# The last stage of a two-layer cross-attention kernel: three steps moved from VectorE to ScalarE, and another order of VectorE's turn

## The chip, the cores and the metric

The kernel runs on one core of a Trainium2 chip. Its engines work in parallel, each through its own list of instructions in order, and wait for one another on semaphores: TensorE (PE in the rows; PEld is its weight load), VectorE (DVE), ScalarE (ACT), GpSimd (POOL) and SyncE (SP), which issues the transfers. The metric is the device time of one execution in microseconds.

## The reference

Two layers run over 32 sequences of 56 tokens with 256 features: a cross-attention and a mixture of experts, then a cross-attention with 8-bit fake quantisation and a dense feed-forward layer with 4-bit fake quantisation. The change lies in the last stage, which computes the end of the third part and the whole of the fourth:

```python
out = _qdq(o) @ _qdq(wp).T + bp          # end of the quantised cross-attention
x = x + out
xn = (x - mean(x)) / sqrt(var(x) + 1e-5)
x_q = clip(round(xn / s1), -8, 7) * s1   # values of fake_quant
h = x_q @ W1_q.T + b1_q
h_q = clip(round(relu(h) / s2), 0, 15) * s2
x = x + h_q @ W2_q.T + b2_q
```

`_qdq(o)` scales each row by its largest magnitude over 127, rounds, and clips to -127 and 127.

## The kernel before

The 1792 tokens are 16 tiles of 112 rows (`TT`). Most of the run goes to the stages ahead; the last one, `final_phase`, first quantises and turns the weights and then goes through the tiles. A tile's steps, in the order of its data:

- GpSimd `bias_o` adds biases to the attention's output `ot` and to the row of `xs`.
- VectorE `quantise_o` (L2270 to L2276) finds the row's scale, multiplies and adds `MAGIC` (which rounds), subtracts it again and clamps above, clamps below, and writes float16 `oq`.
- TensorE `turn_o` transposes `oq`; ScalarE `take_o` copies the result out of PSUM; TensorE `project` multiplies by `wp`.
- VectorE `residual` (L2284 to L2289) adds the product to the row of `xs` and takes mean and variance; GpSimd `rstd` (L2185) raises the variance to -1/2, and L2190 prepares `xr`.
- VectorE `quantise_x` (L2297 to L2300) normalises, rounds, clamps above, clamps below, and writes float16 `xq`.
- TensorE `turn_x`, ScalarE `take_x`, TensorE `layer1` (L2371), ScalarE `relu` (L2222, eight pieces of `hb`).
- VectorE `quantise_h` (L2304, L2306) rounds and clamps `hb` into `hq`; TensorE `layer2` (L2380); VectorE `finish` (L2313) adds `xr`; SyncE stores.

The order of the work is written out by hand. `pipeline` (L82) gives an engine a list of steps with distances: in turn n each step handles tile n plus its distance. TensorE's list is turn_x 0, project 1, layer1 0, turn_o 2, layer2 -1; ScalarE's is take_x 0, relu 0, take_o 2; GpSimd's is rstd 1, bias_o 3; SyncE's is load 3, store -1. Turns 3 to 12 run in a loop, two at a time; the others are written out. `hb`, `xn`, `xq`, `ob` and `hq` have one buffer each, so a step that writes one waits for the step that last read it: relu waits for `hq_ready` of the tile before (L2218).

Of the kernel before, what the change touches and what calls it, by code (L numbers as in the profile page):

```python
# [9 lines left out]
ALU = mybir.AluOpType  # L10
ACT = mybir.ActivationFunctionType
# [46 lines left out]
def wait(eng, sem, value):  # L58

    if isinstance(value, int) and value <= 0:  # L60
        return
    eng.wait_ge(sem, value)
# [41 lines left out]
def passed(eng, gate):  # L104

    eng.sem_inc(gate, 1)
# [1981 lines left out]
def final_phase(nc, g, io):  # L2088

    with phase(nc) as (ctx, a):  # L2090
# [14 lines left out]
        mx = a.sb("f_mx", [128, 2])  # L2105
        ma = a.sb("f_ma", [128, 2])
        ot = a.sb("f_ot", [TT, 2, H])
        ob = a.sb("f_ob", [TT, H])
        am = a.sb("f_am", [TT, 2, 2])
        oq = a.sb("f_oq", [TT, 2, H], F16)  # L2110
        oT = a.sb("f_oT", [128, KC, TT], F16)
# [19 lines left out]
        o_in = [a.sem(f"f_o_in{i}") for i in range(2)]  # L2131
        out_done = [a.sem(f"f_out{i}") for i in range(2)]
        at = {}
        names = ("dve max_ready max_all wT_done wT_hi w16_done w16_taken oq_ready oT_done oT_taken y_done "
                 "var rstd xq_ready xT_done xT_taken h_done hq_ready z_done out_ready "
                 "prep ob_ready xr_ready xb_ready relu_done quant_o resid quant_x quant_h")
        s = {n: a.sem("f_" + n) for n in names.split()}
        block = ctx.enter_context(nc.Block())

        S1, S2, SW1, SW2, RS1, RW1, RW2, P1, P2, R1, R2, KAP, RS2 = range(13)  # L2140
# [4 lines left out]
        @block.sync  # L2145
        def _(sp):
            sp.dma_start(wp[:], io.wp.rearrange("(c p) n -> p c n", p=128)).then_inc(w_in, 16)
            sp.dma_start(w1[:], io.W1.rearrange("(c p) n -> p c n", p=128)).then_inc(w_in, 16)
            sp.dma_start(w2[:], io.W2.rearrange("(c p) n -> p c n", p=128)).then_inc(w_in, 16)
            with nc.allow_non_contiguous_dma(reason="1024 values"):  # L2150
                sp.dma_start(b1[:], io.b1.rearrange("(c p) -> p c", p=128)).then_inc(w_in, 16)
            for n, v in enumerate((io.bkv[H:2 * H], io.bp, io.b2)):
                sp.dma_start(rows[:, n], v.rearrange("(a n) -> a n", a=1).to_broadcast([TT, H])).then_inc(w_in, 16)  # L2153
            for n, v in enumerate((io.s1, io.s2)):
                sp.dma_start(col(n), v.rearrange("(a n) -> a n", a=1).to_broadcast([128, 1])).then_inc(w_in, 16)

            def load(t, k, _):

                wait(sp, s["oq_ready"], t - 1)
                sp.dma_start(ot[:, k], io.o1[ds(t * TT, TT), :]).then_inc(o_in[k], 16)  # L2160

            def store(t, k, _):
                sp.wait_ge(s["out_ready"], t + 1)
                sp.dma_start(io.out[ds(t * TT, TT), :], yt[:, k]).then_inc(out_done[k], 16)

            pipeline(sp, NT, [(load, 3), (store, -1)])
            for k in range(2):
                sp.wait_ge(out_done[k], 16 * (NT // 2))

        @block.gpsimd  # L2170
        def _(pool):
            pool.wait_ge(s["max_ready"], 2)
            nc.gpsimd.partition_all_reduce(ma[:], mx[:], 128, bass.bass_isa.ReduceOp.max).then_inc(s["max_all"], 1)
            pool.wait_ge(s["prep"], 1)

            def bias_o(t, k, half):

                pool.wait_ge(o_in[k], 16 * half + 16)
                nc.gpsimd.tensor_tensor(ot[:, k], ot[:, k], rows[:, 0], ALU.add).then_inc(s["ob_ready"], 1)  # L2179
                xrow = g.xs[:, ds(t, 1), :].rearrange("p a n -> p (a n)")  # L2180
                nc.gpsimd.tensor_tensor(xrow, xrow, rows[:, 1], ALU.add).then_inc(s["xr_ready"], 1)

            def rstd(t, k, _):
                pool.wait_ge(s["var"], t + 1)
                nc.gpsimd.tensor_tensor(rs[:], ve[:], g.mhalf[0:TT, 0:1], ALU.pow).then_inc(s["rstd"], 1)  # L2185


                wait(pool, s["out_ready"], t - 1)
                xrow = g.xs[:, ds(t, 1), :].rearrange("p a n -> p (a n)")
                nc.gpsimd.tensor_tensor(xr[:, k], xrow, rows[:, 2], ALU.add).then_inc(s["xb_ready"], 1)  # L2190

            pipeline(pool, NT, [(rstd, 1), (bias_o, 3)])

        @block.scalar
        def _(act):
            for c in range(KC):
                act.wait_ge(s["wT_done"], c + 1)
                nc.scalar.activation(wpT[:, 0, c], p0[c][:, 0:H], ACT.Copy, scale=WS).then_inc(s["wT_hi"], 1)
            for n in range(4):
                act.wait_ge(s["w16_done"], n + 1)  # L2200
                if n < 2:
                    out, src = w1T[:, n], p16[:]
                else:
                    out, src = w2T[:, 4 * (n - 2):4 * (n - 2) + 4].rearrange("p f n -> p (f n)"), p16[:]
                nc.scalar.activation(out, src, ACT.Copy).then_inc(s["w16_taken"], 1)

            def take_o(t, k, _):
                act.wait_ge(s["oT_done"], t + 1)
                nc.scalar.activation(oT[:], pO, ACT.Copy).then_inc(s["oT_taken"], 1)

            def take_x(t, k, _):
                act.wait_ge(s["xT_done"], t + 1)
                nc.scalar.activation(xT[:], pX[:], ACT.Copy).then_inc(s["xT_taken"], 1)

            def relu(t, k, _):


                wait(act, s["hq_ready"], t)  # L2218
                for j in range(2):
                    act.wait_ge(s["h_done"], 2 * t + j + 1)  # L2220
                    for f in range(4 * j, 4 * j + 4):
                        nc.scalar.activation(hb[:, f], pH[j][:, f % 4], ACT.Relu,  # L2222
                                             bias=b1[:, f:f + 1]).then_inc(s["relu_done"], 1)

            pipeline(act, NT, [(take_x, 0), (relu, 0), (take_o, 2)])

        @block.vector
        def _(dve):
# [34 lines left out]

            def quantise_o(t, k, _):
                q = Counted(dve, s["quant_o"])
                q.n = 6 * t
                dve.wait_ge(s["ob_ready"], t + 1)
                wait(dve, s["oq_ready"], t)
                scale, recip = am[:, k, 0:1], am[:, k, 1:2]
                q(nc.vector.tensor_reduce(scale, ot[:, k], AX.X, ALU.max, apply_absolute_value=True)).done()  # L2270
                q(nc.vector.tensor_scalar(scale, scale, 1 / 127.0, 1e-8, ALU.mult, ALU.max)).done()
                q(nc.vector.reciprocal(recip, scale)).done()
                q(nc.vector.tensor_scalar(ob[:], ot[:, k], recip, MAGIC, ALU.mult, ALU.add)).done()  # L2273
                q(nc.vector.tensor_scalar(ob[:], ob[:], MAGIC, 127.0, ALU.subtract, ALU.min)).done()  # L2274
                q(nc.vector.tensor_scalar(recip, scale, 1 / WS, None, ALU.mult)).done()
                nc.vector.tensor_scalar(oq[:, k], ob[:], -127.0, None, ALU.max).then_inc(s["oq_ready"], 1)  # L2276

            def residual(t, k, _):
                q = Counted(dve, s["resid"])
                q.n = 3 * t  # L2280
                xrow = g.xs[:, ds(t, 1), :].rearrange("p a n -> p (a n)")
                dve.wait_ge(s["xr_ready"], t + 1)
                dve.wait_ge(s["y_done"], t + 1)
                q(nc.vector.scalar_tensor_tensor(xrow, pY[0:TT, :], am[:, k, 1:2], xrow, ALU.mult, ALU.add)).done()  # L2284
                passed(dve, gate)
                q(nc.vector.bn_stats(st6[:], xrow)).done()
                passed(dve, gate)
                q(nc.vector.bn_aggr(mv[:, k], st6[:])).done()
                nc.vector.tensor_scalar(ve[:], mv[:, k, 1:2], LN_EPS, None, ALU.add).then_inc(s["var"], 1)  # L2289

            def quantise_x(t, k, _):
                q = Counted(dve, s["quant_x"])
                q.n = 3 * t
                xrow = g.xs[:, ds(t, 1), :].rearrange("p a n -> p (a n)")
                dve.wait_ge(s["rstd"], t + 1)
                wait(dve, s["xq_ready"], t)
                q(nc.vector.tensor_scalar(xn[:], xrow, mv[:, k, 0:1], rs[:], ALU.subtract, ALU.mult)).done()  # L2297
                q(nc.vector.tensor_scalar(xn[:], xn[:], col(RS1, TT), MAGIC, ALU.mult, ALU.add)).done()  # L2298
                q(nc.vector.tensor_scalar(xn[:], xn[:], MAGIC, 7.0, ALU.subtract, ALU.min)).done()  # L2299
                nc.vector.tensor_scalar(xq[:], xn[:], -8.0, None, ALU.max).then_inc(s["xq_ready"], 1)  # L2300

            def quantise_h(t, k, _):
                dve.wait_ge(s["relu_done"], 8 * t + 8)
# [9 lines left out]
                nc.vector.scalar_tensor_tensor(yt[:, k], pZ[0:TT, :], col(P2, TT), xr[:, k], ALU.mult,  # L2313
                                               ALU.add).then_inc(s["out_ready"], 1)

            pipeline(dve, NT, [(quantise_o, 2), (quantise_h, -1), (residual, 1), (finish, -1), (quantise_x, 1)])

        @block.tensor
        def _(pe):
# [141 lines left out]
```

## Time and profile before

| | us |
|---|---|
| median of 3 runs | 4845.54 |
| lowest and highest | 4841.5, 4850.21 |
| the profiled execution's own time | 4849.14 |
| its span | 4847.0 |

Busy over the whole span: PE 80%, DVE 73%, ACT 50%, POOL 57%. These shares are means over stages with different limits, so the stage that is changed has to be read by itself: its tile turns run from about 4705 to 4844 us of the span. A row of a timeline gives start and length in us, the engine, the line of the kernel, what is written from what, how many instructions, and in brackets how long the engine had been idle and for what. A wait for several semaphores is put down to the one that came last.

### The profile page before, as it was taken

The numbers are of one execution on the slowest core, as the hardware profiler recorded it, in microseconds if no ns is written. First come the engines' busy times: TensorE is split into PE (matmuls) and PEld (weight loads), VectorE is DVE, ScalarE is ACT, GpSimd is POOL, SyncE is SP. The second block draws the span as 40 slices with busy tenths as digits, with TensorE's granted clock in tenths as the row PEclk, the third lists the DMA queues.
The fourth block names the chain that finished last, engine by engine and source line by source line (L and its number), as shares of the span: only waits on it lengthen the run. The fifth ranks groups of instructions, "written<-read, shape, count | busy, mean of one in ns | idle before, by whom it ended". The sixth has DMA issues, their size and how long they took to land. (4 is left out here: it accounts for less than half of the span.)

```text
span 4847.0 us, 104716 instructions
## 1 busy us (share of the span) xinstructions
PE 3880.9 (80%) x34578; PEld 2964.0 (61%) x34579; DVE 3529.1 (73%) x5415; ACT 2403.6 (50%) x3575; POOL 2784.4 (57%) x2174
## 2 busy tenths in 40 slices
PE   3749999989989998999998800885169999999945
PEld 2426777767767776777776700774147776777734
DVE  4947778778877887888775263345779888888957
ACT  1325555545555554555554113332147777777743
POOL 2557777767767776777772134334635555555532
PEclk9869999999999999999999955997589999999966
DMA  5256798888887897888875536555344444444410
GB/s 208 84 138 141 148 168 156 151 149 159 156 157 150 156 164 143 156 164 159 162 142 88 194 113 175 137 145 145 107 125 128 125 118 126 116 126 124 113 42 26
DMA packets 1405382, 664.64 MB, mean 137 GB/s; under 512 B 1227169, under 2 KB 1334305, under 8 KB 1400462
## 3 DMA queue, kind: packets, MB, share of 16 engines
q1 hardware_dynamic: 1376702, 617.09, 59.2%
q0 software_dynamic: 9216, 22.03, 1.5%
q10 hardware_dynamic: 19008, 19.40, 1.2%
q8 instruction: 290, 4.75, 0.4%
q14 instruction: 166, 1.36, 0.1%
HBM read 188.99 MB, written 146.01 MB: 69 GB/s over the span
## 5 line engine op out<-in xcount | busy, mean ns | idle before, releaser
L1860 POOL TENSOR_TENSOR b_pTl<-b_pe,b_pTh 125x1344 f16<-125x1344 f32 x192 | 540.2, 2813 | 484.2 <-ACT b_pTh L1919 460.6
L111 PE MATMUL a_pa<-a_pTh,a_ch 125*128 125x224 f16 x3072 | 797.5, 260 | 3.4 <-DMA a_pTl<-a_pl 3.2
L112 PE MATMUL a_pa<-a_pTl,a_ch 125*128 125x224 f16 x3072 | 796.4, 259 | 0.0
L113 PE MATMUL a_pa<-a_pTh,a_cl 125*128 125x224 f16 x3072 | 796.4, 259 | 0.0
L820 POOL TENSOR_TENSOR a_ksq<-a_kb 125x512 f32<-125x512 f32 x384 | 474.2, 1235 | 343.5 <-DVE a_kb L753 275.4
L837 POOL TENSOR_TENSOR a_kb<-a_kb,a_rk 125x512 f32<-125x512 f32 x384 | 538.9, 1403 | 68.8 <-POOL a_rk L831 34.6
L692 ACT ACTIVATE a_pr<-a_pr,a_nmax 112x1500 f32<-112x1500 f32 x256 | 395.8, 1546 | 368.0 <-DVE a_nmax L771 367.9
L785 DVE SCALAR_TENSOR_TENSOR a_pl<-a_pr,a_inv,a_ph 112x1500 f16<-112x1500 f32 x256 | 498.9, 1949 | 46.7 <-ACT a_ph L699 45.8
L1965 DVE TENSOR_REDUCE b_mx<-b_ps 112x3 f32<-112x1500 f32 x256 | 439.0, 1715 | 96.7 <-PE b_ps L2042 95.3
L699 ACT ACTIVATE a_ph<-a_pr,a_inv 112x1500 f16<-112x1500 f32 x256 | 395.5, 1545 | 224.0 <-DVE a_inv L780 224.0
L771 DVE CUSTOM_DVE_ANT_0 a_pr<-a_ps,a_mask 112x1500 f32<-112x1500 f32 x256 | 439.0, 1715 | 78.1 <-PE a_ps L113 60.4
L1912 ACT ACTIVATE b_pe<-b_pt 125x448 f32<-125x448 f32 x768 | 393.8, 542 | 166.8 <-PE b_pt L2064 161.6
L741 DVE TENSOR_REDUCE a_ssk<-a_ksq 125x8 f32<-125x1024 f32 x192 | 233.9, 1218 | 224.9 <-POOL a_ksq L820 224.0
L111 PE MATMUL a_pw<-a_wk,a_cT 128*128 128x512 f16 x768 | 301.1, 392 | 90.2 <-DVE a_kTl L759 45.4
L682 ACT ACTIVATE a_kTh<-a_pw 128x500 f16<-128x500 f32 x384 | 225.3, 587 | 251.8 <-PE a_pw L863 250.0
L1919 ACT ACTIVATE b_pTh<-b_pe 125x1344 f16<-125x1344 f32 x256 | 337.1, 1317 | 4.7 <-PE b_po L2080 1.5
L831 POOL TENSOR_TENSOR a_rk<-a_rk,mhalf 125x8 f32<-125x8 f32 x192 | 314.4, 1637 | 37.3 <-POOL a_rk L827 37.3
L112 PEld LDWEIGHTS a_pa<-a_pTl,a_ch 125*128 125x128 f16 x3072 | 301.3, 98 | 24.5 <-issue 1.1
L111 PEld LDWEIGHTS a_pa<-a_pTh,a_ch 125*128 125x128 f16 x3072 | 300.7, 98 | 24.6 <-issue 5.4
L111 PE MATMUL a_ps<-a_kTh,a_qh 128*112 128x500 f16 x768 | 293.8, 383 | 21.3 <-DVE a_nmax L771 20.4
L759 DVE TENSOR_TENSOR a_kTl<-a_pw,a_kTh 128x500 f16<-128x500 f32 x384 | 256.3, 674 | 72.1 <-ACT a_kTh L682 71.9
L753 DVE SCALAR_TENSOR_TENSOR a_kb<-a_pw,a_bk 125x512 f32<-125x512 f32 x384 | 262.7, 685 | 57.9 <-PE a_pw L113 53.0
(381 smaller groups left out, 10911.5 us busy)
## 6 DMA issues: line engine op xcount, KB each, us to landing
b_ks<-b_kn SPq DMA_DIRECT2D x768, 93.8 KB
scratch_cT<-a_cT SPq DMA_DIRECT2D x64, 768.0 KB, 5.5
b_cT<-scratch_cT SPq DMA_DIRECT2D x32, 1536.0 KB
a_ctx<-ctx SPq DMA_DIRECT2D x128, 360.0 KB
scratch_yd<-e_y SPq DMA_DIRECT2D x88, 256.0 KB
scratch_xd<-q_zero ACTq DMA_DIRECT2D x4, 4736.0 KB
scratch_oT<-a_ot SPq DMA_DIRECT2D x32, 448.0 KB, 9.4
m_oT<-scratch_oT SPq DMA_DIRECT2D x16, 896.0 KB
```

Of the source, the lines that this page charges most:

```text
L111: nc.tensor.matmul(out, a_hi, b_hi, start=start, stop=False)
L112: nc.tensor.matmul(out, a_hi, b_lo, start=False, stop=False)
L113: return nc.tensor.matmul(out, a_lo, b_hi, start=False, stop=stop)
L692: nc.scalar.activation(pr[:, n % 2], pr[:, n % 2], ACT.Exp, scale=-1.0, bias=nmax[:, par, n:n + 1], accum_out=rsum[:, par, n:n + 1]).then_ ...
L699: nc.scalar.activation(ph[:, n % 2, :, 0:KP], pr[:, n % 2].rearrange("p (k c) -> p k c", c=KP), ACT.Copy, scale=inv[:, par, n:n + 1]).then ...
L771: nc.vector.tensor_tensor_reduce(out=pr[:, n % 2].rearrange("p (a k) -> p a k", k=500), in0=ps_s[0:RP, :, 0:500], in1=mask[:].rearrange("p ...
L785: nc.vector.scalar_tensor_tensor(pl[:, n % 2, :, 0:KP], pr[:, n % 2].rearrange("p (k c) -> p k c", c=KP), inv[:, par, n:n + 1], ph[:, n % ...
L820: nc.gpsimd.tensor_tensor(ksq[:, n % 4], kb[0:KP, n % KBN], kb[0:KP, n % KBN], ALU.mult).then_inc(s["k_squared"], 1)
L837: nc.gpsimd.tensor_tensor(k4, k4, rk[:, 1, NKV * t:NKV * t + NKV].unsqueeze(2) .to_broadcast([KP, NKV, HD]), ALU.mult).then_inc(s["k_norme ...
L1860: nc.gpsimd.tensor_tensor(pTl[:, n % 2, :, 0:RP], pe_[:, n % NP], pTh[:, n % 2, :, 0:RP], ALU.subtract).then_inc(s["l_pool"], 1)
L1912: nc.scalar.activation(pe_[:, r % NP, 4 * third:4 * third + 4], ps_t[at % 2][0:KP, 0:4 * RP].rearrange("p (k c) -> p k c", c=RP), ACT.Exp) ...
L1965: nc.vector.tensor_reduce(mx[:, par, n], ps_s[0:RP, :, 0:500], AX.X, ALU.max).then_inc(s["max_ready"], 1)
```

## The change

ScalarE gets three steps. `normalise` computes the normalised row of `x` as Identity(scale * x + bias), with the scale from `rs` and the bias -mean * rs; VectorE computes -mean in `residual`, GpSimd the product behind `rstd`. `cast_o` and `cast_x` subtract `MAGIC` from the rounded rows and write them as float16; `MAGIC` stands in a constant tile that GpSimd fills once. The clamps on VectorE now act on the values that still carry `MAGIC`, both bounds in one operation, so `quantise_o` has six operations instead of seven and `quantise_x` two instead of four. `ob` gets two buffers. ScalarE's list becomes take_x 0, relu 0, normalise 1, cast_o 2, take_o 2, cast_x 1. VectorE's list has `residual` first.

```diff
-        ob = a.sb("f_ob", [TT, H])
+        ob = a.sb("f_ob", [TT, 2, H])
+        nmr = a.sb("f_nmr", [TT, 2])
+        negm = a.sb("f_negm", [128, 1])
...
         def _(pool):
+            nc.gpsimd.memset(negm[:], -MAGIC).then_inc(s["lowered"], 1)
...
             def rstd(t, k, _):
                 pool.wait_ge(s["var"], t + 1)
                 nc.gpsimd.tensor_tensor(rs[:], ve[:], g.mhalf[0:TT, 0:1], ALU.pow).then_inc(s["rstd"], 1)
+                pool.wait_ge(s["rstd"], 2 * t + 1)
+                passed(pool, p_gate)
+                nc.gpsimd.tensor_tensor(nmr[:, 1:2], nmr[:, 0:1], rs[:], ALU.mult).then_inc(s["rstd"], 1)
...
+            def cast_o(t, k, _):
+                act.wait_ge(s["ob_done"], t + 1)
+
+                wait(act, s["oT_done"], t - 1)
+                nc.scalar.activation(oq[:, k], ob[:, k], ACT.Identity, bias=negm[0:TT]).then_inc(s["oq_ready"], 1)
+
+            def normalise(t, k, _):
+                act.wait_ge(s["rstd"], 2 * t + 2)
+
+                wait(act, s["xq_ready"], t)
+                xrow = g.xs[:, ds(t, 1), :].rearrange("p a n -> p (a n)")
+                nc.scalar.activation(xn[:], xrow, ACT.Identity, scale=rs[:], bias=nmr[:, 1:2]).then_inc(s["xn_ready"], 1)
+
+            def cast_x(t, k, _):
+                act.wait_ge(s["xn_done"], t + 1)
+
+                wait(act, s["xT_done"], t)
+                nc.scalar.activation(xq[:], xn[:], ACT.Identity, bias=negm[0:TT]).then_inc(s["xq_ready"], 1)
...
-            pipeline(act, NT, [(take_x, 0), (relu, 0), (take_o, 2)])
+            act.wait_ge(s["lowered"], 1)
+            pipeline(act, NT, [(take_x, 0), (relu, 0), (normalise, 1), (cast_o, 2), (take_o, 2), (cast_x, 1)])
...
             def quantise_o(t, k, _):
...
-                q(nc.vector.tensor_scalar(ob[:], ot[:, k], recip, MAGIC, ALU.mult, ALU.add)).done()
-                q(nc.vector.tensor_scalar(ob[:], ob[:], MAGIC, 127.0, ALU.subtract, ALU.min)).done()
+                q(nc.vector.tensor_scalar(ob[:, k], ot[:, k], recip, MAGIC, ALU.mult, ALU.add)).done()
                 q(nc.vector.tensor_scalar(recip, scale, 1 / WS, None, ALU.mult)).done()
-                nc.vector.tensor_scalar(oq[:, k], ob[:], -127.0, None, ALU.max).then_inc(s["oq_ready"], 1)
+                nc.vector.tensor_scalar(ob[:, k], ob[:, k], MAGIC + 127.0, MAGIC - 127.0, ALU.min,
+                                        ALU.max).then_inc(s["ob_done"], 1)
 
             def residual(t, k, _):
...
                 q(nc.vector.bn_aggr(mv[:, k], st6[:])).done()
+                q(nc.vector.tensor_scalar(nmr[:, 0:1], mv[:, k, 0:1], -1.0, None, ALU.mult)).done()
                 nc.vector.tensor_scalar(ve[:], mv[:, k, 1:2], LN_EPS, None, ALU.add).then_inc(s["var"], 1)
 
             def quantise_x(t, k, _):
...
-                dve.wait_ge(s["rstd"], t + 1)
-                wait(dve, s["xq_ready"], t)
-                q(nc.vector.tensor_scalar(xn[:], xrow, mv[:, k, 0:1], rs[:], ALU.subtract, ALU.mult)).done()
+                dve.wait_ge(s["xn_ready"], t + 1)
                 q(nc.vector.tensor_scalar(xn[:], xn[:], col(RS1, TT), MAGIC, ALU.mult, ALU.add)).done()
-                q(nc.vector.tensor_scalar(xn[:], xn[:], MAGIC, 7.0, ALU.subtract, ALU.min)).done()
-                nc.vector.tensor_scalar(xq[:], xn[:], -8.0, None, ALU.max).then_inc(s["xq_ready"], 1)
+                nc.vector.tensor_scalar(xn[:], xn[:], MAGIC + 7.0, MAGIC - 8.0, ALU.min,
+                                        ALU.max).then_inc(s["xn_done"], 1)
...
-            pipeline(dve, NT, [(quantise_o, 2), (quantise_h, -1), (residual, 1), (finish, -1), (quantise_x, 1)])
+            pipeline(dve, NT, [(residual, 1), (quantise_o, 2), (quantise_h, -1), (finish, -1), (quantise_x, 1)])
```

## Rows read from the trace of the kernel before

**Rows 1.** Busy time by engine, TensorE clock and DMA share, two steady turns

```profile
4774.00:4791.00 17.00, 8.88 (x64) 7.50 (x64) 14.21 (x37) 5.35 (x20) 5.46 (x8) 0.60 0.09 27
```

**Rows 2.** Chain of waits, two pairs of turns, share of the stretch by line

```profile
by line: issue 17.2%; PE f_pZ L2380 15.2%; DVE f_xn L2298 7.9%; DVE f_xn L2299 7.9%; DVE f_hb L2304 7.7%; DVE f_xn L2297 7.0%; DVE f_hq L2306 5.5%; DVE f_am L2270 4.7%; DVE f_ob L2273 4.0%; DVE f_ob L2274 3.4%; POOL f_rs L2185 3.1%; DVE xs 
```

**Rows 3.** Timeline, turn that starts at 4774.42: start, length, engine, line, operation, idle before

```profile
4774.42 0.48 DVE L2284 SCALAR_TENSOR_TENSOR xs<-f_pY,f_am,xs 112x256 f32 x1
...
4774.63 1.95 PE L2380 MATMUL f_pZ<-f_w2T,f_hq 128*112 128x256 f16 x8 [0.83 <-DVE f_hq L2306]
...
4775.85 0.15 DVE L2289 TENSOR_SCALAR f_ve<-f_mv 112x1 f32<-112x1 f32 x1
...
4776.80 0.48 DVE L2313 SCALAR_TENSOR_TENSOR f_yt<-f_pZ,f_sc,f_xr 112x256 f32<-112x256 f32 x1 [0.80 <-PE f_pZ L2380]
...
4777.48 0.72 POOL L2190 TENSOR_TENSOR f_xr<-xs,f_rows 112x256 f32<-112x256 f32 x1 [0.85 <-DVE f_yt L2313]
4777.64 0.71 DVE L2298 TENSOR_SCALAR f_xn<-f_xn,f_sc 112x256 f32<-112x256 f32 x1
...
4779.73 0.41 DVE L2270 TENSOR_REDUCE f_am<-f_ot 112x1 f32<-112x256 f32 x1
...
4779.86 0.37 PE L2360 MATMUL f_pX<-ident,f_xq 112*128 112x112 f16 x2 [3.28 <-DVE f_xq L2300]
...
4780.02 1.06 PE L2353 MATMUL f_pY<-f_wpT,f_oT 128*112 128x256 f16 x4
...
4780.27 0.36 ACT L2213 ACTIVATE f_xT<-f_pX 128x224 f16<-128x224 f16 x1 [3.33 <-PE f_pX L2360]
...
4780.94 0.29 DVE L2274 TENSOR_SCALAR f_ob<-f_ob 112x256 f32<-112x256 f32 x1
...
4781.46 0.29 DVE L2276 TENSOR_SCALAR f_oq<-f_ob 112x256 f16<-112x256 f32 x1
4781.67 0.68 DVE L2304 TENSOR_SCALAR f_hb<-f_hb,f_sc 128x896 f32<-128x896 f32 x1
...
4782.38 0.63 DVE L2306 TENSOR_SCALAR f_hq<-f_hb 128x896 f16<-128x896 f32 x1
```

**Rows 4.** Timeline, the turn after it

```profile
4783.06 1.08 PE L2380 MATMUL f_pZ<-f_w2T,f_hq 128*112 128x256 f16 x8 [0.30 <-DVE f_hq L2306]
4783.12 2.07 ACT L2222 ACTIVATE f_hb<-f_pH,f_b 128x112 f32<-128x112 f32 x8 [2.50 <-DVE f_hq L2306]
...
4784.58 0.55 POOL L2185 TENSOR_TENSOR f_rs<-f_ve,mhalf 112x1 f32<-112x1 f32 x1 [4.93 <-DVE f_ve L2289]
4785.03 0.41 ACT L2209 ACTIVATE f_oT<-f_p 128x224 f16<-128x224 f16 x1
...
4787.51 0.29 DVE L2300 TENSOR_SCALAR f_xq<-f_xn 112x256 f16<-112x256 f32 x1
...
4788.20 0.42 DVE L2270 TENSOR_REDUCE f_am<-f_ot 112x1 f32<-112x256 f32 x1 [0.40 <-issue]
...
4791.41 0.48 DVE L2284 SCALAR_TENSOR_TENSOR xs<-f_pY,f_am,xs 112x256 f32 x1
```

**Rows 5.** Who waited for whom in the stage: us in total, times, longest

```profile
ACT f_hb L2222 <- DVE f_hq L2306: 34.5, 13, 3.0
```

**Rows 6.** Groups by line, ScalarE, whole run: shapes, count, busy us, mean ns, idle

```profile
L1912 ACT ACTIVATE b_pe<-b_pt 125x448 f32<-125x448 f32 x768 | 393.8, 542 | 166.8 <-PE b_pt L2064 161.6
...
L711 ACT ACTIVATE a_ot<-a_po,a_bv 128x224 f16<-128x224 f32 x128 | 57.3, 448 | 103.2 <-PE a_po L113 102.9
...
L283 ACT ACTIVATE q_qTh<-q_pT,q_wcol 128x448 f16<-128x448 f32 x64 | 38.8, 628 | 31.0 <-PE q_pT L380 29.6
```

**Rows 7.** Timeline, ends of the full turns and of the first drain turn

```profile
4721.36 0.41 DVE L2270 TENSOR_REDUCE f_am<-f_ot 112x1 f32<-112x256 f32 x1
...
4829.25 0.68 DVE L2304 TENSOR_SCALAR f_hb<-f_hb,f_sc 128x896 f32<-128x896 f32 x1
...
4835.35 0.68 DVE L2304 TENSOR_SCALAR f_hb<-f_hb,f_sc 128x896 f32<-128x896 f32 x1
```

More of the change, by code:

```diff
@@ L2133, in final_phase @@
         at = {}
-        names = ("dve max_ready max_all wT_done wT_hi w16_done w16_taken oq_ready oT_done oT_taken y_done "
+        names = ("xn_ready xn_done ob_done lowered dve max_ready max_all wT_done wT_hi w16_done w16_taken oq_ready oT_done oT_taken y_done "
                  "var rstd xq_ready xT_done xT_taken h_done hq_ready z_done out_ready "
@@ L2137, in final_phase @@
         s = {n: a.sem("f_" + n) for n in names.split()}
+        p_gate = a.sem("f_p_gate")
         block = ctx.enter_context(nc.Block())
@@ L2265, in quantise_o @@
                 q = Counted(dve, s["quant_o"])
-                q.n = 6 * t
+                q.n = 5 * t
                 dve.wait_ge(s["ob_ready"], t + 1)
-                wait(dve, s["oq_ready"], t)
+                wait(dve, s["oq_ready"], t - 1)
                 scale, recip = am[:, k, 0:1], am[:, k, 1:2]
@@ L2272, in quantise_o @@
                 q(nc.vector.reciprocal(recip, scale)).done()
-                q(nc.vector.tensor_scalar(ob[:], ot[:, k], recip, MAGIC, ALU.mult, ALU.add)).done()
-                q(nc.vector.tensor_scalar(ob[:], ob[:], MAGIC, 127.0, ALU.subtract, ALU.min)).done()
+                q(nc.vector.tensor_scalar(ob[:, k], ot[:, k], recip, MAGIC, ALU.mult, ALU.add)).done()
                 q(nc.vector.tensor_scalar(recip, scale, 1 / WS, None, ALU.mult)).done()
-                nc.vector.tensor_scalar(oq[:, k], ob[:], -127.0, None, ALU.max).then_inc(s["oq_ready"], 1)
+                nc.vector.tensor_scalar(ob[:, k], ob[:, k], MAGIC + 127.0, MAGIC - 127.0, ALU.min,
+                                        ALU.max).then_inc(s["ob_done"], 1)
             def residual(t, k, _):
                 q = Counted(dve, s["resid"])
-                q.n = 3 * t
+                q.n = 4 * t
                 xrow = g.xs[:, ds(t, 1), :].rearrange("p a n -> p (a n)")
@@ L2292, in quantise_x @@
                 q = Counted(dve, s["quant_x"])
-                q.n = 3 * t
-                xrow = g.xs[:, ds(t, 1), :].rearrange("p a n -> p (a n)")
-                dve.wait_ge(s["rstd"], t + 1)
-                wait(dve, s["xq_ready"], t)
-                q(nc.vector.tensor_scalar(xn[:], xrow, mv[:, k, 0:1], rs[:], ALU.subtract, ALU.mult)).done()
+                q.n = t
+                dve.wait_ge(s["xn_ready"], t + 1)
                 q(nc.vector.tensor_scalar(xn[:], xn[:], col(RS1, TT), MAGIC, ALU.mult, ALU.add)).done()
-                q(nc.vector.tensor_scalar(xn[:], xn[:], MAGIC, 7.0, ALU.subtract, ALU.min)).done()
-                nc.vector.tensor_scalar(xq[:], xn[:], -8.0, None, ALU.max).then_inc(s["xq_ready"], 1)
+                nc.vector.tensor_scalar(xn[:], xn[:], MAGIC + 7.0, MAGIC - 8.0, ALU.min,
+                                        ALU.max).then_inc(s["xn_done"], 1)
             def quantise_h(t, k, _):
```

## The prediction

> **What bounds the kernel now.** The change touches the last stage alone, some 140 us of 4847. I read four views of it. The table by stretches comes first: in two steady turns of 17.00 us VectorE is busy 14.21 us, ScalarE 5.35, GpSimd 5.46, TensorE 8.88 [rows 1]. So VectorE is the fullest engine, and still it stands still 2.8 us per pair. The chain of waits says what the pair is made of: nearly all of it is VectorE's own lines, its issue gaps, and TensorE's L2380 (15.2%), the second layer whose result `finish` waits for [rows 2]. The timeline then gives the order: a turn is 8.5 us (L2284 at 4774.42, two turns later at 4791.41) [rows 3, 4]. The reader should see how the hand-overs are covered in this order: while TensorE runs L2380 for tile n-1, VectorE does `residual` of tile n+1 (L2284 to L2289); while TensorE turns and projects (L2360, L2353), VectorE does `quantise_o` (L2270 to L2276) and `quantise_h`. Last, who waited for whom: ScalarE's relu L2222 waited 34.5 us, 13 times, for VectorE's L2306 [rows 5]. `hb` is a single buffer, so relu of tile n can't start before `quantise_h` of tile n-1 has ended. That row costs nothing today, because what stands behind relu on ScalarE (`take_o`) isn't wanted soon. It decides the forecast.
>
> **The change, part by part.** Every engine walks its list in order, so I follow turn n through the new lists.
>
> *Work taken from VectorE.* `quantise_x` has two operations instead of four: the normalise moves to ScalarE, two clamps become one, and the cast moves. `quantise_o` loses one of two clamps (L2274, 0.29 us and a step of 0.03 [rows 3]), and its cast to ScalarE is replaced by the one clamp left at about the same 0.29 us. `residual` gains one [112x1] operation, 0.15 us as L2289 plus the 0.03 between L2304's end and L2306's start: 0.18 [rows 3]. GpSimd gains a [112x1] product; its price lies between about nothing and the 0.55 of the power on the same shape [rows 4]. It is hidden: normalise on ScalarE comes up some 4 us later (below). If that cover were gone it would cost those 0.55. The memset and the wait for it lie ahead of the weights and cost nothing. The load and store queue of SP keeps its order; its loads are issued tiles ahead.
>
> *Wait one, new: VectorE before `finish`.* `finish` now stands straight behind `quantise_h`, with nothing between. It needs TensorE's layer2(n-1). On TensorE that is queued behind turn_o(n+2), which now needs `cast_o`(n+2); on ScalarE `cast_o` is queued behind `normalise` and behind all eight relus of tile n, and relu waits for `quantise_h`(n-1) [rows 5]. So from the end of `quantise_h`, one after another: relu, normalise, cast_o, turn_o, layer2, finish. Queued behind the waiting `finish` on VectorE are `quantise_x` and the whole next turn.
>
> *Wait two, new: VectorE before `residual`.* `residual` is first in the turn and needs project(n+1), behind turn_x(n) on TensorE, which needs `cast_x`(n), which needs `quantise_x`(n), the last thing VectorE did. Before, 3.2 us of VectorE work covered that; now nothing does.
>
> So a turn is one closed chain. Its length:
>
> A, VectorE from `residual` to `quantise_h`: L2284's start to L2289's end is 1.58, plus 0.18 is 1.76. An issue gap before `quantise_o`: 0.40 where nothing covers it [rows 4], none where a slow operation does [rows 3]; nothing will, so 0.35. `quantise_o`: L2270's start to L2304's start is 1.94, less 0.32, is 1.62. `quantise_h`: L2304's start to L2306's end, 1.34 [rows 3]. Together 5.07.
>
> B, ScalarE: 0.11 from L2306's end (4783.01) to relu's start; 1.91 from relu to the next ScalarE operation (L2209) [rows 4]. An Identity with one per-partition bias is 0.448 at 224 columns; a per-partition scale makes 448 columns cost 0.628 instead of 0.542, so 0.086 for a second one [rows 6]. `cast_o` at 256 columns: estimate 0.47 (between 0.448 and 0.628). `normalise`, with scale and bias: 0.56, of which the next hides 0.16, as L2209 started 0.16 before L2222 ended [rows 4]; 0.40. Together 0.11 + 1.91 + 0.40 + 0.47 = 2.89.
>
> C, TensorE: 0.05 hand-over (L2306's end to L2380's start [rows 4]), turn_o 0.16 (L2360 to L2353) and layer2 1.95 [rows 3]: 2.16. The other end for layer2 is 1.08 [rows 4]: it is the same eight matmuls at the other of the clock's two levels (1.2 and 2.4 GHz); the mean granted clock of the pair is 0.60, nearer the lower [rows 1], and TensorE will work no more in a longer turn. I take 1.95.
>
> D, `finish` and `quantise_x`: 0.22 from L2380's end to L2313, 0.84 from there to the second operation, and 0.71 for that one, since GpSimd starts its three additions just then (L2190 at 4777.48, L2298 takes 0.71 beside it) [rows 3]. An operation of this size takes 0.29 without them [rows 4], the low end. 1.77.
>
> E, `cast_x` on ScalarE: 0.11 + 0.47 + 0.05 = 0.63.
>
> F, TensorE turns and projects, 4779.86 to 4781.08, is 1.22, and 0.22 to VectorE as in D [rows 3]: 1.44. (TensorE to ScalarE is only 0.04, L2360's end to L2213.)
>
> The sum is 5.07 + 2.89 + 2.16 + 1.77 + 0.63 + 1.44 = 13.96 us per turn. Normalise's input is ready at about A's 1.76 + 0.08 + 0.55 + 0.55 = 2.9, and ScalarE comes to it at 7.1: that is the cover of 4 us. layer1 runs beside A.
>
> Turns 1 to 13 hold the whole chain. Before, they took 4721.36 to 4829.25, 107.9 us [rows 7]; now 13 x 13.96 = 181.5: +73.6. Turn 14 has no turn_o, so layer2 doesn't wait for relu: E + F + 1.76 + 1.34 + 0.05 + 1.95 + D = 8.9 against 6.1 [rows 7], +2.8. Turn 15 only has the extra `cast_x`, +0.6. The first turns: the extra casts less what VectorE saves, estimate +1 (0 to 2). Sum +78.0.
>
> **Against the skill.** The rows price a 256-column clamp at 0.29 on VectorE and my cast at 0.47 on ScalarE. The Trainium skill, "ScalarE: Activation LUTs", "Rules for kernel authors", says to give additions, products and clamps to VectorE; in "What ACT_TABLE_LOAD costs" it prices an activation with one pointer operand at about 280 ns + 0.833 ns per column, and 93 ns for each further one. By that figure the casts would be 0.49 and normalise 0.59 (an estimate), which adds 0.07 per turn, 1 us in all; no row here has this shape.
>
> **The rivals.** (1) *Faster: VectorE's busy time sets the turn.* Per turn it sheds one 0.70 clamp, about 0.40 of normalise and 0.32 in `quantise_o`, and gains 0.18: 1.24. 13 times that is 16, so about 4829. For it speaks that VectorE is fullest [rows 1]; against it, that the stalls it must have covered are in program order. It would decide only if layer2's and project's results lay ready when VectorE comes to them; the wait on L2306 [rows 5] forbids it. Chance 2%. The Trainium skill, "Perfetto Trace Analysis", "Optimizing Scalar/DVE Operations", says that offloading to ScalarE may make sense where VectorE is saturated; this rival is that rule here, and the 2.8 us of standstill per pair speak against saturation. (2) *Relu isn't in the way* (cast_o gets past it): a turn without B's 2.89 is 11.1, 38 us less, 4885. Only if I misread an order; 2%. (3) *The clock rises for layer2 and project:* 0.87 and half of project's 1.06 less, 1.40 a turn, 18 us, 4905. For it, the 1.08 in every second turn [rows 4]; against it, that TensorE's work is thinner in a longer turn. 9%. (4) *More friction:* an uncovered issue gap of 0.40 at normalise and at cast_o, and GpSimd's power holding up `quantise_o` by 0.55, is 1.35 a turn, 18 us: 4941. 8%. (5) *The change doesn't act* (the stage's order is as before): 4846, 1%.
>
> **How the numbers follow.** The profiled execution was 4849.14 us, 2.1 above its span and 3.6 above the median of 4845.54; 4849.14 + 78.0 is 4927.1, and by the median 4923.5. I predict 4923. Forecast 78%, rivals 2, 2, 9, 8 and 1%. The range takes in rivals 3 and 4: a turn of 12.2 to 15.5 us, 4899 to 4942. About 0.2%, 10 us, is what a measurement of this kernel can tell from no change; only rivals 1 and 5 come that low: faster 2%, same 1%, slower 97%.
>
> **What would show it.** In the changed profile, VectorE should stand still about 5 us before `finish`, put down to TensorE's second layer, and about 2 us before `residual`, put down to project; relu should still wait for `quantise_h`; cast_o should start right behind relu and normalise; the turn should be near 14 us, with VectorE busy some 6 of it. A turn below 8.5 us makes the prediction wrong at its root; a turn of 11 says that relu isn't in the chain; one of 12.5 that the clock rose.

## The result, and the profile after

The changed kernel takes 4916.35 us (median of 4 runs, 4907.25 to 4924.78) against 4847.86 of the kernel before on the same chip: the ratio is 1.0142, with a 95% interval of 1.0125 to 1.0159. The prediction was 4923 in a range of 4899 to 4942. The profiled execution took 4924.78 us, its span 4923.0.

The times of both kernels scatter by 9 to 23 us from run to run, and the profiles show a scatter of that size ahead of the stage: its first tile begins anywhere between 4705 and 4728 us in the ten executions profiled here, though the stages ahead of it are the same in all of them. So the length of the stage is the sharper measure. I take it from the start of the first `quantise_o` to the end of the last `finish`: 139.13 us before (4704.98 to 4844.11), 213.34 us after (4706.70 to 4920.04). That is +74.2 us, where +78.0 was forecast.

The table by stretches of the changed kernel, one turn of the loop (columns as in [rows 1]: busy time and count of TensorE, its weight load, VectorE, ScalarE and GpSimd, then granted clock, DMA share and GB/s):

```profile
4780.64:4794.50 13.86, 4.77 (x35) 4.01 (x33) 5.66 (x17) 4.17 (x13) 2.87 (x5) 0.50 0.06 17
```

A turn is 13.86 us here and 13.70 in the next, where two turns were 17.00 [rows 1]. VectorE is busy 5.66 us of it and stands still for 8.2; per turn it was busy 7.1 before. It has lost 1.4 us of work and gained 6.8 us of waiting. The granted clock has gone from 0.60 to 0.50, the lower of TensorE's two levels.

The chain of waits over two turns, to be held against [rows 2]:

```profile
by line: PE f_pZ L2405 12.5%; ACT f_hb L2248 12.1%; issue 10.4%; PE f_pY L2378 6.5%; DVE f_xn L2324 5.6%; DVE xs L2311 5.4%; DVE f_hb L2329 5.0%; DVE f_hq L2331 4.6%; ACT f_xq L2239 3.8%; ACT f_xn L2233 3.5%; DVE f_yt L2338 3.5%; DVE f_st L
```

Before, nearly all names in it were VectorE's. Now ScalarE's relu is second, at 12.1%, and project, `cast_x` and normalise stand in it.

Who waited for whom in the stage (us in total, times, longest):

```profile
PE f_p L2369 <- ACT f_oq L2226: 97.0, 16, 7.0
DVE f_yt L2338 <- PE f_pZ L2405: 77.1, 16, 5.4
ACT f_hb L2248 <- DVE f_hq L2331: 76.4, 14, 6.0
...
PE f_pX L2385 <- ACT f_xq L2239: 34.0, 16, 2.3
DVE xs L2311 <- PE f_pY L2378: 33.2, 16, 2.8
```

Relu's wait for `quantise_h` is up from 34.5 to 76.4 us [rows 5]. Behind it stands the new one, VectorE's wait of 77.1 us for layer2 ahead of `finish`. `residual`, which never waited for project before, now does so for 33.2 us. TensorE in turn waits for the two casts.

One turn on the timeline, with the lines that were read in [rows 3, 4]:

```profile
4780.64 0.48 DVE L2311 SCALAR_TENSOR_TENSOR xs<-f_pY,f_am,xs 112x256 f32 x1 [2.12 <-PE f_pY L2378]
...
4782.27 0.15 DVE L2317 TENSOR_SCALAR f_ve<-f_mv 112x1 f32<-112x1 f32 x1
...
4782.56 0.42 DVE L2297 TENSOR_REDUCE f_am<-f_ot 112x1 f32<-112x256 f32 x1
...
4784.19 0.68 DVE L2329 TENSOR_SCALAR f_hb<-f_hb,f_sc 128x896 f32<-128x896 f32 x1
4784.90 0.63 DVE L2331 TENSOR_SCALAR f_hq<-f_hb 128x896 f16<-128x896 f32 x1
4785.64 2.06 ACT L2248 ACTIVATE f_hb<-f_pH,f_b 128x112 f32<-128x112 f32 x8 [5.76 <-DVE f_hq L2331]
4787.55 0.65 ACT L2233 ACTIVATE f_xn<-xs,f_nmr,f_rs 112x256 f32 x1
4788.04 0.55 ACT L2226 ACTIVATE f_oq<-f_ob,f_negm 112x256 f16<-112x256 f32 x1
...
4788.65 0.37 PE L2369 MATMUL f_p<-ident,f_oq 112*128 112x112 f16 x2 [6.76 <-ACT f_oq L2226]
...
4788.81 1.91 PE L2405 MATMUL f_pZ<-f_w2T,f_hq 128*112 128x256 f16 x8
...
4790.92 0.48 DVE L2338 SCALAR_TENSOR_TENSOR f_yt<-f_pZ,f_sc,f_xr 112x256 f32<-112x256 f32 x1 [5.39 <-PE f_pZ L2405]
4791.32 0.34 DVE L2323 TENSOR_SCALAR f_xn<-f_xn,f_sc 112x256 f32<-112x256 f32 x1
...
4791.59 0.72 POOL L2197 TENSOR_TENSOR f_xr<-xs,f_rows 112x256 f32<-112x256 f32 x1 [8.18 <-DVE f_yt L2338]
4791.70 0.76 DVE L2324 TENSOR_SCALAR f_xn<-f_xn 112x256 f32<-112x256 f32 x1
...
4792.49 0.51 ACT L2239 ACTIVATE f_xq<-f_xn,f_negm 112x256 f16<-112x256 f32 x1 [3.08 <-DVE f_xn L2324]
...
4793.06 0.37 PE L2385 MATMUL f_pX<-ident,f_xq 112*128 112x112 f16 x2 [2.33 <-ACT f_xq L2239]
...
4793.22 1.06 PE L2378 MATMUL f_pY<-f_wpT,f_oT 128*112 128x256 f16 x4
...
4794.50 0.48 DVE L2311 SCALAR_TENSOR_TENSOR xs<-f_pY,f_am,xs 112x256 f32 x1 [2.04 <-PE f_pY L2378]
```

The reader can go down this fence as down a stair: nearly every line starts where the one above it ends (GpSimd's L2197 stands beside it). VectorE's last line before the gap ends at 4785.53; then relu, normalise and cast_o on ScalarE, two transposes and layer2 on TensorE, and only at 4790.92 does VectorE go on. Before, `residual` lay at this place.

### The profile page after: what moved, and what is told of

It reads as the page before. It is cut to its first block and busy times, and to the rows that moved or that the text cites. A ratio compares the mean times of both kernels' runs of the same rounds, so it can differ in the third digit from the quotient of the medians.

```text
span 4923.0 us, 104829 instructions
## 1 busy us (share of the span) xinstructions
PE 3896.7 (79%) x34578; PEld 2974.2 (60%) x34579; DVE 3508.5 (71%) x5383; ACT 2426.1 (49%) x3623; POOL 2781.7 (57%) x2191
## 3 DMA queue, kind: packets, MB, share of 16 engines
q14 instruction: 168, 1.37, 0.1%
## 5 line engine op out<-in xcount | busy, mean ns | idle before, releaser
L837 POOL TENSOR_TENSOR a_kb<-a_kb,a_rk 125x512 f32<-125x512 f32 x384 | 537.7, 1400 | 68.8 <-POOL a_rk L831 34.5
```

The source lines that it names most:

```text
L837: nc.gpsimd.tensor_tensor(k4, k4, rk[:, 1, NKV * t:NKV * t + NKV].unsqueeze(2) .to_broadcast([KP, NKV, HD]), ALU.mult).then_inc(s["k_norme ...
```

## The experiments

The theory: a turn is one closed chain, made by two waits of VectorE that the new order leaves uncovered (`finish` for layer2, `residual` for project), the first of them lengthened by relu, normalise and cast_o, which stand ahead of layer2. Two rivals: the work put on ScalarE costs by itself, whatever the order; and TensorE's clock, 0.50 in the stage instead of 0.61, makes the difference.

| kernel | VectorE's order | on ScalarE | other | stage, us | turn in the loop, us | ratio to before (95%) |
|---|---|---|---|---|---|---|
| before | old | no | | 139.1 | 8.50 | 1 |
| order only | residual first | no | | 185.6 | 11.69 | 1.0086 (1.0064 to 1.0109) |
| ScalarE only | old | yes | | 176.6 | 11.27 | 1.0061 (1.0039 to 1.0083) |
| changed, again | residual first | yes | | 212.4 | 13.78 | 1.0154 (1.0127 to 1.018) |
| layer2 first | residual first | yes | layer2 ahead of turn_o | 172.9 | 10.71 | 1.0069 (1.0046 to 1.0092) |
| two hb | residual first | yes | two buffers of hb | 172.3 | 10.64 | 1.0063 (1.0042 to 1.0085) |
| ScalarE, layer2 first | old | yes | layer2 ahead of turn_o | 131.6 | 7.46 to 7.85 | 0.9975 (0.9963 to 0.9986) |
| best | quantise_h first | yes | layer2 ahead of turn_o | 121.1 | 6.53 to 7.23 | 0.9953 (0.9936 to 0.9971) |
| best order, nothing moved | quantise_h, quantise_o first | no | layer2 ahead of turn_o | 134.8 | 8.06 to 8.33 | 0.9995 (0.9981 to 1.0008) |

The stage and the turn are from the one profiled execution, a turn from one `residual` to the next. A single number is the mean of two turns once they repeat, a range takes in all turns of the loop.

**The changed kernel again** (no edit), profiled beside the next three.

> The changed kernel once more, with its own profile, as the measure for the three runs beside it and to see whether the spread of its times (4907 to 4925 us) lies in the last stage. Closed-chain theory: turns of 13.7 to 13.9 us again, TensorE's granted clock 0.50 through the stage, about 4916 us, ratio to the kernel before 1.014. Rival (the clock decides the spread): in some executions the clock rises beside layer2 and project, turns fall to about 12.5 us, and the stage is up to 18 us shorter.

4925.23 us in the median, ratio 1.0154. Relu waits for `quantise_h` as long as above, 76.4 us, and `finish` for layer2 nearly so:

```profile
DVE f_yt L2338 <- PE f_pZ L2405: 76.2, 16, 5.4
```

The stage is 212.43 us. 15 of the 16 layer2 groups took 1.91 to 1.96 us; only the last, in the drain (the last turns, which take in no new tile), ran at 1.08, and that is the 0.9 us by which the stage is shorter. The turns are equal to 0.02 us in both profiles. So the clock doesn't rise in the turns of these two executions. They don't settle where the spread of the kernel's times comes from: they took 4924.78 and 4923.96 us, while the kernel's eight runs go from 4907 to 4941.

**The order alone.**

```diff
 # the kernel before, VectorE
-            pipeline(dve, NT, [(quantise_o, 2), (quantise_h, -1), (residual, 1), (finish, -1), (quantise_x, 1)])
+            pipeline(dve, NT, [(residual, 1), (quantise_o, 2), (quantise_h, -1), (finish, -1), (quantise_x, 1)])
```

> The kernel before with only VectorE's order of the changed kernel (residual first), no step moved to ScalarE. Closed-chain theory: the order alone opens both waits, without relu and the casts in them. From the end of quantise_x: 1.5 (turn and project, seen by VectorE) + 1.58 residual + 0.2 + 1.94 quantise_o + 1.34 quantise_h + 2.2 (layer2 and back) + 0.4 finish + 2.4 quantise_x = 11.5 us a turn against 8.3: 13 x 3.2 + 5 for the edges = +46, about 4894, ratio 1.0095. Rival (what costs is the added work on ScalarE and its hand-overs, 1.7 us of activations a turn): nothing of it is in this kernel, so 4848, ratio 1.000.

Measured: 11.69 us a turn, 1.0086, and the two waits stand in its profile:

```profile
DVE f_yt L2313 <- PE f_pZ L2380: 35.6, 16, 3.1
...
DVE xs L2284 <- PE f_pY L2353: 25.3, 16, 2.2
```

In the kernel before, the same view has for layer2:

```profile
DVE f_yt L2313 <- PE f_pZ L2380: 11.1, 10, 3.1
```

These 11.1 us have become 35.6, and the 25.3 for project are new; before, no wait of `residual` for project is listed. Nothing runs on ScalarE here that didn't before. So the first rival falls for this half: the order by itself makes 46 of the 74 us of the stage. The second rival isn't touched here, for layer2 ran at 1.91 to 1.96 us in every turn of this kernel too.

**ScalarE's steps alone.**

```diff
 # the changed kernel, VectorE
-            pipeline(dve, NT, [(residual, 1), (quantise_o, 2), (quantise_h, -1), (finish, -1), (quantise_x, 1)])
+            pipeline(dve, NT, [(quantise_o, 2), (quantise_h, -1), (residual, 1), (finish, -1), (quantise_x, 1)])
```

> The changed kernel with VectorE's old order (quantise_o, quantise_h, residual, finish, quantise_x), all three steps still on ScalarE. Closed-chain theory: residual covers a part of the wait for layer2, but normalise now waits for it (1.77 + 1.0 for GpSimd's power and product behind quantise_h), cast_o behind normalise and layer2 behind cast_o: 2.9 + 1.05 + 2.2 + 0.2 + 1.5 from the end of quantise_h to that of quantise_x, then 0.3 + 1.65 + 1.34: 11.1 us a turn, +39 us, about 4887, ratio 1.008. Rival (ScalarE's added work costs by itself, whatever VectorE's order): as the changed kernel, about 4916, ratio 1.014.

Measured: 11.27 us a turn, 1.0061.

```profile
DVE f_yt L2338 <- PE f_pZ L2405: 62.5, 16, 4.5
...
DVE f_am L2297 <- POOL f_ot L2183: 8.7, 13, 0.9
...
DVE xs L2311 <- PE f_pY L2378: 2.1, 3, 1.1
```

The wait for project is gone (33.2 to 2.1), the one for layer2 still 62.5: cast_o stays behind relu and normalise, and layer2 behind cast_o. One wait wasn't in the expectation: `quantise_o`, first in this order, waits for GpSimd's `bias_o` (8.7 us in all, about 0.7 a turn where I had put a gap of 0.3); that is more than the 0.17 us by which the turn is longer than expected. The steps on ScalarE so cost 37 us with the old order, and 28 on top of the new one (213.3 less 185.6).

**Layer2 ahead of turn_o.** One line on TensorE; not an operation more or less.

```diff
 # the changed kernel, TensorE
-            pipeline(pe, NT, [(turn_x, 0), (project, 1), (layer1, 0), (turn_o, 2), (layer2, -1)])
+            pipeline(pe, NT, [(turn_x, 0), (project, 1), (layer1, 0), (layer2, -1), (turn_o, 2)])
```

> The changed kernel with one edit on TensorE: layer2 stands ahead of turn_o, so layer2 and finish no longer wait for relu, normalise and cast_o. Closed-chain theory: from the end of quantise_h, finish starts at 2.2 us instead of 5.4; quantise_x then waits for normalise (relu 2.0, normalise 0.65), so it starts at about 2.75 instead of 5.8: 10.8 us a turn instead of 13.8, 39 us less than the changed kernel, about 4877, ratio to the kernel before 1.006. Rival (ScalarE's added work costs by itself, or the time goes to the wait before residual alone): as the changed kernel, 4916, ratio 1.014.

Measured: 10.71 us a turn, 3.1 less than the changed kernel; the stage is 40 us shorter. A part of its timeline:

```profile
4800.22 0.63 DVE L2331 TENSOR_SCALAR f_hq<-f_hb 128x896 f16<-128x896 f32 x1
4800.96 2.07 ACT L2248 ACTIVATE f_hb<-f_pH,f_b 128x112 f32<-128x112 f32 x8 [5.76 <-DVE f_hq L2331]
...
4800.98 1.95 PE L2405 MATMUL f_pZ<-f_w2T,f_hq 128*112 128x256 f16 x8 [3.77 <-DVE f_hq L2331]
4802.87 0.65 ACT L2233 ACTIVATE f_xn<-xs,f_nmr,f_rs 112x256 f32 x1
4803.13 0.48 DVE L2338 SCALAR_TENSOR_TENSOR f_yt<-f_pZ,f_sc,f_xr 112x256 f32<-112x256 f32 x1 [2.28 <-PE f_pZ L2405]
...
4803.55 0.35 DVE L2323 TENSOR_SCALAR f_xn<-f_xn,f_sc 112x256 f32<-112x256 f32 x1
```

layer2 starts 0.13 us after `quantise_h` ends (4800.85), beside relu, and `finish` 2.3 us after it instead of 5.4. `quantise_x` then starts just as normalise ends (4803.52), as expected. The same ScalarE work, the same clock (layer2 at 1.95) and the same order of VectorE stand in this kernel; what is gone is relu, normalise and cast_o between `quantise_h` and layer2. So neither rival explains these 40 us. What the clock costs in the 34 us that remain against the kernel before, this run doesn't say.

**Two buffers of hb.** The same link cut at its other end: relu no longer waits.

```diff
 # the changed kernel
-        hb = a.sb("f_hb", [128, FB, TT])
+        hb = a.sb("f_hb", [128, 2, FB, TT])
...
-                wait(act, s["hq_ready"], t)
+                wait(act, s["hq_ready"], t - 1)
...
-                        nc.scalar.activation(hb[:, f], pH[j][:, f % 4], ACT.Relu,
+                        nc.scalar.activation(hb[:, k, f], pH[j][:, f % 4], ACT.Relu,
```

(and `hb[:, k]` in `quantise_h`.)

> The changed kernel with two buffers for hb, so that relu of tile n no longer waits for quantise_h of tile n-1; both orders as changed. Closed-chain theory: relu then runs beside residual and quantise_o, cast_o and turn_o are done about when quantise_h is, and layer2 starts at once: 4.9 to the end of quantise_h, 2.2 to finish, 1.55, 0.6 and 1.44: 10.7 us a turn against 13.8, a stage of about 173 us against 213, ratio to the kernel before about 1.007. Rival (the single buffer isn't the cause; TensorE's clock at its lower level through the stage is): 1.015, a stage of 213.

Measured: 10.64 us a turn, a stage of 172.3, 1.0063.

```profile
DVE f_yt L2338 <- PE f_pZ L2405: 36.1, 16, 3.6
...
DVE xs L2311 <- PE f_pY L2378: 33.2, 16, 2.8
...
ACT f_hb L2248 <- PE f_pH L2396: 20.0, 16, 1.3
```

Relu waits for layer1 alone now, and the wait for layer2 has shrunk from 77.1 to 36.1, to what layer2 itself takes. Two different edits at the two ends of the same link give back the same 40 us.

**ScalarE's steps, the old order, and layer2 first.**

> The three steps on ScalarE, VectorE's old order, and layer2 ahead of turn_o on TensorE. Closed-chain theory: layer2 is covered by residual; what comes last before quantise_x is normalise, 2.9 us after quantise_h (residual 1.77, GpSimd 1.0) plus 0.65; quantise_x ends at 4.8, then 0.3 + 1.65 + 1.34: 8.1 us a turn, against 8.3 of the kernel before: a stage of about 137 us against 139, ratio 0.999, no difference to be told. Rival (work on ScalarE costs by itself): 1.005 or more.

Measured: 0.9975, 131.6 us of stage; better than expected.

```profile
DVE f_xn L2323 <- ACT f_xn L2233: 14.6, 15, 1.7
DVE f_yt L2338 <- PE f_pZ L2405: 12.4, 13, 3.6
...
DVE xs L2311 <- PE f_pY L2378: 2.4, 3, 1.1
```

What ends last before `quantise_x` is now normalise (14.6 us in total), as worked out, and both waits of the changed kernel are nearly gone. The size was off: I had put 8.1 us for the turn; in one that took 7.46 `quantise_x` ended 4.53 us after `quantise_h` (4775.56 to 4780.09) instead of 4.8, and the issue gap of 0.3 ahead of `quantise_o` (time in which VectorE waited for nothing that the profile shows; it starts at 4780.06) didn't appear. The two make up the difference for this turn. In the turns of 7.8 us `quantise_x` starts just as late after `quantise_h` (3.44 us), but its first operation, L2323, takes 0.75 to 0.80 us instead of 0.35 to 0.45: there GpSimd's second addition (L2183) has begun before it, and in the short turns it begins after it.

**A version meant to cover every wait.** Drawn from the chain: `quantise_h` covers the wait for project, `residual` and `quantise_o` cover layer2, `quantise_o` and `finish` cover GpSimd and normalise.

```diff
 # the changed kernel
-            pipeline(dve, NT, [(residual, 1), (quantise_o, 2), (quantise_h, -1), (finish, -1), (quantise_x, 1)])
+            pipeline(dve, NT, [(quantise_h, -1), (residual, 1), (quantise_o, 2), (finish, -1), (quantise_x, 1)])
...
-            pipeline(pe, NT, [(turn_x, 0), (project, 1), (layer1, 0), (turn_o, 2), (layer2, -1)])
+            pipeline(pe, NT, [(turn_x, 0), (project, 1), (layer1, 0), (layer2, -1), (turn_o, 2)])
```

> The three steps on ScalarE, VectorE in the order quantise_h, residual, quantise_o, finish, quantise_x, and TensorE with layer2 ahead of turn_o. Closed-chain theory: quantise_h covers the wait for project, residual and quantise_o cover layer2, quantise_o and finish cover GpSimd and normalise. From the end of quantise_x: 2.04 to residual, 1.77 + 0.2 + 1.65, finish 0.4, quantise_x 1.14: 7.25 us a turn, a stage of about 125 us against 139, 14 us less than the kernel before, about 0.997. Rival (VectorE's busy time isn't what is left; ScalarE's hand-overs keep the turn near 8.3): 1.000.

Measured: 4834.88 us against 4854.45 of the kernel before beside it, 0.9953; the stage is 121.1 us, 18 less than before. Two turns by stretches:

```profile
4763.56:4777.17 13.61, 8.65 (x68) 7.03 (x66) 11.95 (x34) 8.79 (x26) 7.70 (x11) 0.62 0.11 34
```

13.61 us for two turns, VectorE busy 11.95 of them: now it is near to what bounds the stage. A part of the first one's timeline, and project in the second:

```profile
4768.33 1.37 POOL L2183 TENSOR_TENSOR f_ot<-f_ot,f_rows 112x256 f32<-112x256 f32 x1
4768.44 0.67 DVE L2329 TENSOR_SCALAR f_hb<-f_hb,f_sc 128x896 f32<-128x896 f32 x1
...
4769.15 1.03 DVE L2331 TENSOR_SCALAR f_hq<-f_hb 128x896 f16<-128x896 f32 x1
...
4769.28 1.06 PE L2378 MATMUL f_pY<-f_wpT,f_oT 128*112 128x256 f16 x4
...
4769.66 1.10 POOL L2185 TENSOR_TENSOR xs<-xs,f_rows 112x256 f32 x1
...
4770.56 0.48 DVE L2311 SCALAR_TENSOR_TENSOR xs<-f_pY,f_am,xs 112x256 f32 x1 [0.38 <-PE f_pY L2378]
...
4771.63 1.91 PE L2405 MATMUL f_pZ<-f_w2T,f_hq 128*112 128x256 f16 x8
...
4773.98 0.48 DVE L2338 SCALAR_TENSOR_TENSOR f_yt<-f_pZ,f_sc,f_xr 112x256 f32<-112x256 f32 x1
...
4776.31 0.61 PE L2378 MATMUL f_pY<-f_wpT,f_oT 128*112 128x256 f16 x4
```

`residual` starts 0.4 us after `quantise_h`, `finish` finds layer2 done (4773.54). One wait is left, that of `residual` for project, and it comes and goes with TensorE's clock: where project takes 1.06 us the turn is 7.00, and where it takes 0.61, as in the last line, `residual` waits for nothing and the turn is 6.61. layer2, which is covered, ran at its slower 1.91 to 1.95 us in all turns but one of this kernel, and the stage is the shortest of all. So in this kernel the lower clock costs time only where nothing covers the link.

**The order that I took for the best, with nothing moved.**

```diff
 # the kernel before
-            pipeline(dve, NT, [(quantise_o, 2), (quantise_h, -1), (residual, 1), (finish, -1), (quantise_x, 1)])
+            pipeline(dve, NT, [(quantise_h, -1), (quantise_o, 2), (residual, 1), (finish, -1), (quantise_x, 1)])
...
-            pipeline(pe, NT, [(turn_x, 0), (project, 1), (layer1, 0), (turn_o, 2), (layer2, -1)])
+            pipeline(pe, NT, [(turn_x, 0), (project, 1), (layer1, 0), (layer2, -1), (turn_o, 2)])
```

> The kernel before, nothing moved to ScalarE, with VectorE in the order quantise_h, quantise_o, residual, finish, quantise_x and layer2 ahead of turn_o on TensorE: how much of the run beside it is order alone. 1.34 + 0.3 + 1.94 + 1.58 + 0.2 + 0.4 + 2.4 = 8.2 us a turn against 8.3: a stage of about 137 us, ratio 0.999. If the gain of the run beside it were order alone, this would be 0.997 too.

Measured: 0.9995, no difference that can be told, though the stage of the profile is 4 us shorter.

```profile
DVE f_yt L2313 <- PE f_pZ L2380: 4.9, 3, 2.8
DVE f_xn L2297 <- POOL f_rs L2185: 3.8, 14, 0.7
```

VectorE hardly waits here either. With its 7.1 us of work per turn there is only a little standstill to win. So the gain of the best version needs both: the work taken off VectorE, and an order that covers the hand-overs it brings. This holds for the two orders compared; here `quantise_o` stands ahead of `residual`, in the best version behind it, and other orders with nothing moved weren't run.

## Why the prediction was right

The forecast named two uncovered waits and what stands in each; both are in the profile with the links in that order, and the runs cut them one by one. Term by term, the first turn of the timeline above:

| term | forecast, us | measured, us | from |
|---|---|---|---|
| A, `residual` to `quantise_h` | 5.07 | 4.89 | 4780.64 to 4785.53 |
| B, relu, normalise, cast_o | 2.89 | 3.06 | to 4788.59 |
| C, turn_o, layer2 | 2.16 | 2.13 | to 4790.72 |
| D, `finish`, `quantise_x` | 1.77 | 1.74 | to 4792.46 |
| E, cast_x | 0.63 | 0.60 | to 4793.06 |
| F, turn_x, project | 1.44 | 1.44 | to 4794.50 |
| turn | 13.96 | 13.86 (13.78 in the mean of two) | |

A was too long because of the issue gap before `quantise_o`: I took 0.35, and it was 0.14 here and 0.03 in the next turn. The forecast read the 0.40 of [rows 4] as a gap that a slow operation would have hidden. The trace of the kernel before shows the loop's branch (L97) on VectorE's queue at this place, at 4787.6; in the new order `quantise_o` is no longer first in the turn, and the branch (4777.9) lies ahead of the wait for project, which covers it. B was too short, since the activations cost more than the rows of other shapes gave. The two errors, 0.18 too much and 0.17 too little, cancel: that the sum came so near is in part luck. Groups by line, ScalarE, changed kernel:

```profile
L2226 ACT ACTIVATE f_oq<-f_ob,f_negm 112x256 f16<-112x256 f32 x16 | 8.7, 543 | 2.3 <-DVE f_ob L2302 2.3
L2239 ACT ACTIVATE f_xq<-f_xn,f_negm 112x256 f16<-112x256 f32 x16 | 8.1, 508 | 40.7 <-DVE f_xn L2324 40.4
L2233 ACT ACTIVATE f_xn<-xs,f_nmr,f_rs 112x256 f32 x12 | 7.8, 646 | 0.0
```

I had 0.47 for a cast and 0.56 for normalise; they took 0.51 (`cast_x`), 0.54 (`cast_o`) and 0.65. Here normalise comes straight behind the eight relus; in the best version, where ScalarE stood still before it, it took 0.60. By the price in the Trainium skill ("ScalarE: Activation LUTs", "What ACT_TABLE_LOAD costs") the estimate was 0.49 and 0.59; the measurements lie nearer to it than to my own estimate, and above both.

The edges: turns 1 to 13 took 178.2 us (from 4723.93, the end of a `quantise_x`, to 4902.16) against 107.9 before [rows 7], +70.3 where +73.6 was forecast: 13.71 us a turn in the mean, 0.25 less than the 13.96. The first drain turn took 8.67 us, forecast 8.9, against 6.1 [rows 7]; what follows it is 0.53 longer, forecast 0.6; the first turns are 0.8 longer, forecast 1.

The rivals. The clock (rival 3) didn't rise: it fell to its lower level for the whole stage, and layer2 took 1.91 to 1.96 us in every turn, as C assumed. Before, every second layer2 ran at 1.08 [rows 4]. No run separates what the level costs in the changed kernel, but two places show its price in a link that nothing covers: the last layer2 of the second profile, at 1.08 instead of 1.96, made the stage 0.9 us shorter, and in the best version a project of 0.61 instead of 1.06 made the turn 0.4 us shorter. By these the upper level in both links would have been worth about 1.3 us a turn, 17 us in 13 turns (an estimate), of the 74. The fall itself cost less than that, for project took 1.06 in the kernel before as well. Relu out of the way (rival 2) gave 10.71 and 10.64 us when I made it so, where the forecast had 11.1: that relu stands in the chain, and about what it costs there, is shown. VectorE's busy time as the bound (rival 1) needed another order on two engines: in the best version a turn is 6.8 us, and with the work left on VectorE, in the best order that I ran for it, it stayed at 8.1 to 8.3. There the advice of the Trainium skill ("Perfetto Trace Analysis", "Optimizing Scalar/DVE Operations") holds, that offloading some work from a saturated VectorE to ScalarE may make sense.

The 74.2 us of the stage stand beside 68.5 between the medians and 75.6 between the two profiled executions. Of the 75.6, 1.7 us come from the later start of the stage (4706.70 against 4704.98). For the medians, which no profile splits, I put the difference down to the scatter ahead of the stage; its cause no run looked into.

## What to carry to other kernels

Moving a step to an idle engine adds hand-overs (here one for each of the three steps: VectorE to ScalarE to TensorE in place of VectorE to TensorE for the casts, GpSimd to ScalarE to VectorE for normalise), and puts the step behind whatever that engine does at the time; ask what stands ahead of it in the list, and who queues behind its result. Where engines work through fixed lists in turns, add up the longest closed chain through the lists before the busy times: here VectorE lost 1.4 us of work a turn and the turn grew by 5.3. And before giving up such a change, look at the order of the lists: two lines, layer2 ahead of turn_o and `quantise_h` first, turned +1.4% into -0.5%.

## What the runs showed of the hardware

In the best version GpSimd's additions lie beside `quantise_h`; in none of the other nine traces does one of them. There L2331 took 1.03 us instead of 0.63, in all twelve such turns, and the GpSimd addition of 112x256 took 1.37 (L2183) and 1.10 (L2185) instead of the 0.72 that it takes with nothing of VectorE beside it (L2185 at 4793.00 in the changed kernel, and the last timeline above). I hadn't expected that GpSimd would be slowed as much as VectorE: in the kernel before, beside `quantise_x`, a VectorE operation of 256 columns took 0.71 instead of 0.29, while L2190 beside it took 0.72 [rows 3, 4]. The 0.65 us by which L2183 is longer are about the length of L2329 beside it (0.67), which wasn't slowed; that would fit an addition that stands still meanwhile, but no run separates this. The shapes differ too (896 columns against 256), and what decides is open.
